# One engine program for three stages, choices stored in the order of experts, and four of six sums on TensorE

**Trace summary.** The page is one execution under the profiler, slowest core; times in us unless marked ns, Lnnn a source line. Parts: engine busy times, 40 slices in busy tenths (PEclk is TensorE's granted clock), DMA queues, the critical chain, the costliest instruction groups (busy, mean ns, idle before and its releaser), DMA issues. The chain is left out here.

```text
span 1139.4 us, 24827 instructions
## 1 busy us (share of the span) xinstructions
PE 988.0 (87%) x7200; PEld 920.2 (81%) x7201; DVE 721.9 (63%) x1944; ACT 608.3 (53%) x1545; POOL 600.1 (53%) x776
## 2 busy tenths in 40 slices
PE   5999999999999999999999978885999989989600
PEld 4888999999999999999999967765888888988500
DVE  3543445547657557658557575743787888787668
ACT  3555545455555545545545532132778777877612
POOL 1223443434655655565655676451666666666662
PEclk9999999999999999999999999988999999999955
DMA  5779655665556332232231284232566656655484
GB/s 158 216 200 228 182 170 148 175 183 157 178 186 204 122 92 86 66 113 70 63 120 54 90 294 130 72 120 68 160 172 182 177 162 176 184 171 156 123 360 155
DMA packets 153076, 174.40 MB, mean 153 GB/s; under 512 B 14229, under 2 KB 138396, under 8 KB 152864
## 3 DMA queue, kind: packets, MB, share of 16 engines
q1 hardware_dynamic: 142144, 148.04, 44.0%
q0 software_dynamic: 10848, 25.30, 6.2%
HBM read 102.45 MB, written 77.37 MB: 158 GB/s over the span
## 5 line engine op out<-in xcount | busy, mean ns | idle before, releaser
L848 POOL TENSOR_TENSOR fr_probs<-fr_probs,fr_causal 128x256 f32<-128x256 f32 x128 | 99.2, 775 | 320.2 <-ACT fr_probs L787 320.2
L783 ACT ACTIVATE fr_capped<-fr_ps_s 128x256 f32<-128x256 f32 x128 | 49.1, 384 | 218.8 <-PE fr_ps_s L657 218.8
L1547 POOL DMA_INDIRECT results<-ex_out,ex_number x130 | 128.8, 991 | 54.7 <-issue 54.7
L1133 DVE TENSOR_TENSOR fr_oT_lo<-fr_ps_oT,fr_oT_hi 128x256 fp32r<-128x256 f32 x128 | 54.2, 424 | 133.9 <-ACT fr_oT_hi L777 133.2
L840 POOL DMA_INDIRECT queues<-fr_rows,fr_place_i x96 | 98.2, 1023 | 32.1 <-issue 18.0
L857 POOL TENSOR_TENSOR fr_wo_lo<-fr_wo_raw,fr_wo_hi 128x256 fp32r<-128x256 f32 x128 | 93.2, 728 | 5.9 <-ACT fr_wo_hi L792 5.8
L832 POOL TENSOR_TENSOR fr_pairs<-fr_vT,fr_cT 128x256 f32<-128x256 f32 x128 | 82.4, 644 | 21.2 <-PE fr_ps_y L639 19.2
L638 PE MATMUL fr_ps_y<-fr_pairs,fr_toeplitz 128*128 128x256 f32 x256 | 80.0, 394 | 9.2 <-DVE fr_weighted L1145 6.9
L53 PE MATMUL fr_ps_acc<-fr_wo_hi,fr_oT_hi 128*128 128x256 f32 x256 | 82.4, 322 | 4.5 <-DVE fr_oT_lo L1133 4.0
L657 PE MATMUL fr_ps_s<-fr_qT,fr_kT 128*128 128x128 f32 x512 | 79.2, 277 | 4.2 <-ACT fr_qT L774 2.3
L900 DVE COPY fr_v<-fr_ps_qv 128x512 f32<-128x512 f32 x63 | 43.6, 692 | 61.8 <-PE fr_ps_qv L55 61.8
(11 more groups left out here) (259 smaller groups left out, 3348.7 us busy)
## 6 DMA issues: line engine op xcount, KB each, us to landing
queues<-filler SPq DMA_DIRECT2D x48, 516.0 KB, 5.7
ex_rows<-queues SPq DMA_DIRECT2D x65, 258.0 KB, 2.9
fr_wo_raw<-in_L_attn_w_out_dram SPq DMA_DIRECT2D x128, 128.0 KB, 2.1
fr_toeplitz<-padded_kernels SPq DMA_DIRECT2D x32, 512.0 KB, 4.7
results<-zero_row SPq DMA_DIRECT2D x24, 512.0 KB, 4.4
co_res<-results SPq DMA_DIRECT2D x8, 1536.0 KB, 17.6
ew_gate_up<-in_L_ffn_w_gate_dram SPq DMA_DIRECT2D x36, 176.0 KB
ew_gate_up<-in_L_ffn_w_up_dram SPq DMA_DIRECT2D x36, 176.0 KB
```

What stands on the lines that cost most here:

```text
L848: pool.tensor_tensor(half, half, causal[:].unsqueeze(1).broadcast_to([P, GB, N]), ALU.mult)\
L1133: dve.tensor_tensor(oT_lo[:], ps_oT[:, 0:T], oT_hi[:].bitcast(F32), ALU.subtract)\
L1547: pool.indirect_dma_start(results, bass.IndirectOffsetOnAxis(ap=number[h][:, a:a + 1], axis=0), out[h][a][:], None, bounds_check=results.s ...
```

**Old kernel.**

| view | PE | DVE | ACT | POOL |
|---|---|---|---|---|
| busy us in the whole span (share) | 988.0 (87%) | 721.9 (63%) | 608.3 (53%) | 600.1 (53%) |
| busy us of the 40 us from 900 to 940 | 36.91 | 32.52 | 31.11 | 25.52 |
| busy us of the 10 us from 1100 to 1110 | 0.00 | 9.76 | 1.28 | 8.16 |

**Computes.**

```python
x = _layernorm(x + attn(x))            # 16 heads of 128, soft cap 50, causal, a gate for each head
x = _layernorm(x + xattn(x))           # 16 kernels of length 256, by FFT in the reference
# the mixture: T = 2048 tokens, D = 256, E = 32 experts, F = 176, FS = 352
scores = softmax(x2d @ wg_router.T)
topk_w, topk_idx = top_k(scores, 6)
topk_w = topk_w / (sum(topk_w) + 1e-20)
# each expert takes its first C = 2 * (T * 6 // 32) = 768 tokens, the rest is dropped
ye = (silu(xe @ w_gate) * (xe @ w_up)) @ w_down          # for each expert
y = sum over the 6 choices of topk_w * ye[its expert, its place]
sh = (silu(x2d @ ws_gate) * (x2d @ ws_up)) @ ws_down
x = _layernorm(x + y + sh)             # float32 throughout
```

**Change tried.** All stages become one program for each engine in one block, so an engine goes on to the next stage when its own semaphores allow. The choices of a token are numbered by expert instead of by score (`sort_choices`), and the plan becomes five rows of 34 numbers. The 62 blocks of the first 31 experts are written out, with six row buffers, three output buffers and two sets of transposed rows; the pair of the last expert and any third blocks run in a loop. As column k of the choices needs no expert after 26 + k, each column (`results_in[:, :, k, :]`) is loaded into a buffer of its own as soon as SP gets there, behind the loop's loads. VectorE adds columns 0 and 1 to `base`, TensorE sums columns 2 to 5 in PSUM by products with the identity matrix, and VectorE adds that sum.

```diff
-                dve.tensor_tensor(top_shifted[:], top[:], top[:, :, 0:1].broadcast_to([P, GB, 8]), ALU.subtract)\
-                   .then_inc(shifted_ready, 1)
...
+        def sort_choices(g):
+
+            dve.wait_ge(member_ready, g + 1)
+            step(dve.tensor_tensor(ranked[:], member[:], from_last[:].unsqueeze(1).broadcast_to([P, GB, E]), ALU.mult))
+            for b in range(GB):
+                last = dve.max(by_expert[:, b, :], ranked[:, b, :])
+            step(last)
+            step(dve.tensor_tensor(one_hot[:], from_last[:].unsqueeze(1).unsqueeze(1).broadcast_to([P, GB, TOP_K, E]),
+                                   by_expert[:, :, 0:TOP_K].unsqueeze(3).broadcast_to([P, GB, TOP_K, E]), ALU.is_equal))
...
+            step(dve.tensor_tensor(picked[:], one_hot[:], expd[:].unsqueeze(2).broadcast_to([P, GB, TOP_K, E]), ALU.mult))
+            step(dve.tensor_reduce(top_expd[:].rearrange("p b k -> p (b k)"),
+                                   picked[:].rearrange("p b k e -> p (b k) e"), AX.X, ALU.add))
...
+            step(dve.tensor_tensor(table, counts[:].unsqueeze(1).broadcast_to([1, E, E]),
+                                   expert_no[0:1, :].unsqueeze(2).broadcast_to([1, E, E]), ALU.is_equal))
+            step(dve.tensor_tensor(named, table, expert_no[0:1, :].unsqueeze(1).broadcast_to([1, E, E]), ALU.mult))
+            step(dve.memset(listed[:], 0.0))
+            step(dve.tensor_reduce(listed[:, EXPERT, 0:E], named, AX.X, ALU.add))
...
+    def sync(sp):
...
+        for b in range(GB):
+            sp.wait_ge(rows_scattered[b], 16 * TOP_K * GROUPS)
+        extra = extra_count(sp)
+        first_in_loop = sp.value_load(plan[0:1, EXPERT, 0:1], min_val=0, max_val=E - 1)
+        for n in range(NB):
+            if n >= NROWS:
+                rows_freed(n - NROWS + 1)
+            t = at(n)
+            load_rows(t, (t.expert * PER_EXPERT_CAP + n % PER_EXPERT) * BLOCK)
...
+        with sp.Fori(0, extra + 1) as j:
...
+            rows_freed(freed)
+            for t, first_row in zip(in_loop(j), first_rows):
+                load_rows(t, first_row)
+            sp.wait_ge(hi_split, twice)
+            sp.wait_ge(lo_split, once)
+            sp.wait_ge(down_lo_split, twice)
+            weights.load(sp, LAST_W, e, weights.loaded[LAST_W])
...
+        for k in range(TOP_K - 1):
+            all_scattered(PER_EXPERT * (E - TOP_K + k + 1))
+            if k == 0:
+                sp.wait_ge(extra_landed, finished[0])
+            sp.dma_start(slots[k][:], results_in[:, :, k, :]).then_inc(slot_loaded[k], 16)
+        sp.wait_ge(extra_landed, finished[1])
+        for c in range(0, NPAIR, 2):
+            seqs = slice(2 * c, 2 * c + 4)
+            sp.dma_start(slots[TOP_K - 1][:, seqs, :], results_in[:, seqs, TOP_K - 1, :]).then_inc(last_loaded[c // 2], 16)
...
+        for n in range(NB):
+            sums(at(n), n % 2, banks_used=n >= 2)
+            if n + 2 < NB:
+                transpose_rows(at(n + 2), n % 2)
+            if n >= 1:
+                down(at(n - 1), (n - 1) % 2, first=n == 1)
...
+        for k in (TOP_K - 4, TOP_K - 3, TOP_K - 2):
+            pe.wait_ge(slot_loaded[k], 16)
+            for c in range(NPAIR):
...
+                pe.matmul(ps_sum[c], ident, flat(slots[k][:, of_pair(c), :]), start=k == TOP_K - 4, stop=False)
+        for c in range(NPAIR):
+            pe.wait_ge(last_loaded[c // 2], 16)
+            pe.matmul(ps_sum[c], ident, flat(slots[TOP_K - 1][:, of_pair(c), :]), start=False, stop=True)\
+              .then_inc(choices_in_psum, 1)
...
+        for k in range(TOP_K - 4):
+            dve.wait_ge(slot_loaded[k], 16)
+            for c in range(NPAIR):
+                if k >= 1:
+                    dve.wait_ge(base_added, (k - 1) * NPAIR + c + 1)
+                add_to_base(k, c).then_inc(base_added, 1)
...
+            dve.tensor_tensor(part, ps_sum[c], part, ALU.add).then_inc(total_ready, 1)
```

More of the change, by code:

```diff
@@ new lines, in front_stage @@
+    w_hi, w_lo = early.hi, early.lo
+    gate_w, up_w, down_w = shared.gate_w, shared.up_w, shared.down_w
+    x2T_again, silu, hidden = shared.x2T, shared.silu, shared.hidden
+    wo_raw = [s.sb(f"wo_raw{n}", [P, D]) for n in range(2)]
+    wo_hi, wo_lo = ([s.sb(f"wo_{part}{n}", [P, D], F32R) for n in range(2)] for part in ("hi", "lo"))
+    wg_hi, wg_lo = s.sb("wg_hi", [P, KB, H], F32R), s.sb("wg_lo", [P, KB, H], F32R)
+    wg_raw = s.sb("wg_raw", [P, KB, H])
+    xs = [s.sb(f"xs{n}", [P, GB, D]) for n in range(2)]
@@ new lines, in front_stage @@
+    member = s.sb("member", [P, GB, E])
+    earlier, ones = s.sb("earlier", [P, P]), s.sb("ones", [P, P])
+    before = s.sb("before", [P, B + 1, E])
+    place, over = s.sb("place", [P, GB, E]), s.sb("over", [P, GB, E])
+    place_k, place_i = s.sb("place_k", [P, GB, TOP_K]), s.sb("place_i", [P, 2, GB, TOP_K], U32)
+    tags = s.sb("tags", [P, B, TOP_K, 2])
+    rows = [s.sb(f"rows{n}", [P, TOP_K, W]) for n in range(GB)]
+    counts, listed = s.sb("counts", [1, E]), s.sb("listed", [1, 5, E + 2])
@@ new lines, in front_stage @@
+    is_last, is_extra, place_no = s.sb("is_last", [1, E + 2]), s.sb("is_extra", [1, E + 2]), s.sb("place_no", [1, E + 2])
+    N_EXTRA, EXPERT, ROW_A, ROW_B, FREED = range(5)
+    counts_sum, one_row = s.sb("counts_sum", [1, E]), s.sb("one_row", [1, E])
+    raw = [t[:].rearrange("p k w -> p (k w)")[:, 0:KB * CH] for t in rows] \
+        + [outT[:].rearrange("p a l b n -> p (a l b n)")]
+    ps_qv, ps_k, ps_s, ps_oT, ps_o, ps_acc, ps_y, ps_misc = (
+        s.ps(n, [P, 512]) for n in ("ps_qv", "ps_k", "ps_s", "ps_oT", "ps_o", "ps_acc", "ps_y", "ps_misc"))
@@ new lines, in front_stage, with columns @@
+    places_in_psum, places_read = s.sem("places_in_psum"), s.sem("places_read")
+    rows_ready, rows_scattered = ([s.sem(f"{name}{n}") for n in range(GB)]
+                                  for name in ("rows_ready", "rows_scattered"))
+    gu_in_psum, silu_ready, hidden_ready, down_in_psum, base_ready = (
+        s.sem(n) for n in ("gu_in_psum", "silu_ready", "hidden_ready", "down_in_psum", "base_ready"))
+    arena_free = k_in_psum
+    def columns(kind, hg):
+        at = kind * (H // HG) + hg
+        cols = slice(at * CH, (at + 1) * CH)
+        return w_in[:, :, cols], w_hi[:, :, cols], w_lo[:, :, cols]
@@ new lines, in front_stage, with raw_chunk, pieces_before @@
+    V0, Q0, K0, V1, Q1, K1, V2, Q2, K2, V3, Q3, K3 = range(12)
+    chunks = [columns(kind, hg) for hg in range(H // HG) for kind in (2, 0, 1)]
+    first_v, first_q, first_k = (V0, V1, V2, V3), (Q0, Q1, Q2, Q3), (K0, K1, K2, K3)
+    EARLY = 3
+    split_at = {0: V1, 1: Q1, 2: K1, 4: V2, 5: Q2, 6: K2, 8: V3, 9: Q3, 10: K3}
+    copies_at = (3, 7, 11, 12, 13, 14, 15, 16)
+    CPH = H // len(copies_at)
+    def raw_chunk(n):
+        return raw[n % NRAW].rearrange("p (k c) -> p k c", k=KB)
+    def pieces_before(n):
+        return min(GB + max(n - 1, 0) // 2, PIECES)
@@ new lines, in after_places, with in_frame @@
+    def after_places(n, at):
+        g = in_frame(n, at, 3)
+        if n == last_places:
+            return G - 1
+        return g if g != G - 1 else None
+    def in_frame(n, at, back):
+        g = n // H - back
+        return g if n % H == at and 0 <= g < G else None
+    units = [("gate_up", n) for n in range(NFB)]
+    for g in range(G):
+        more = range(NFB * (g + 1), min(NFB * (g + 2), G * NFB))
+        units += [("gate_up", n) for n in more[0:1]] + [("down", g)] + [("gate_up", n) for n in more[1:]]
@@ new lines, in front_stage @@
+    last_places = (G + 2) * H + 1
+    spread = ([NIT + n for n in (2, 3, 5)] + [NIT + 8 + n for n in (0, 1, 3, 4, 5, 7, 8, 9, 11, 12, 13, 15)]
+              + [NIT + 24 + n for n in (0, 1, 2)] + [last_places - 1] + [last_places + n for n in range(13)])
+    assert len(spread) == len(units) == 4 * G
+    units_at = {}
+    for n, unit in zip(spread, units):
+        units_at.setdefault(n, []).append(unit)
+    END = NIT + 3 * H + 4
+    x2T_loads_at = {}
+    for n, unit_list in units_at.items():
+        for kind, u in unit_list:
+            g = u // NFB + NXT
+            if kind == "gate_up" and u % NFB == NFB - 1 and g < G:
+                x2T_loads_at.setdefault(max(n, (g + 3) * H), []).append(g)
@@ new lines, in misc, with gate_up @@
+            if g is not None:
+                pe.wait_ge(x2T_ready, g + 1)
+                for b in range(GB):
+                    for k in range(KB):
+                        last = pe.matmul(ps_misc[:, b * E:(b + 1) * E], x2T[:, k, b * N:(b + 1) * N],
+                                         routerT[:, k, :], start=k == 0, stop=k == KB - 1, skip_group_check=True)
+                last.then_inc(logits_in_psum, 1)
+        def gate_up(u):
+            g, f = divmod(u, NFB)
+            at, size = FB[f]
+            if u == 0:
+                pe.wait_ge(shared_loaded, 16 * (2 + NFB))
+                pe.wait_ge(oT_lo_ready, NIT)
+            if f == 0:
```

(164 more changed lines are left out.)

2423 lines of the change are left out of this document (1110 added, 1313 removed).

**Effect.** Change in run time: -3.5%.

The changed kernel took 1101.53 us (median of 4 runs, 1099.19 to 1103.64) beside 1141.70 us of the kernel before on the same chip: a ratio of 0.9648, 95% interval 0.9624 to 0.9672.

What follows compares the result with a forecast made beforehand. Bounds: the seam between front and experts, TensorE inside the expert stage, and the tail. Sum: 1141 - 12 + 3 - 10 - 14 + 4 - 3 = about 1109 us; predicted 1108 us, range 1086 to 1126.

Steps and rivals of the forecast that it cites:

- The seam: Between front and experts: rows already scattered and no meeting of the engines take about 12 us off.
- The expert stage: TensorE inside the expert stage: only 22 us is idle; deeper buffers and products of the block before take about 10 us.
- The tail: After the experts: column loads in 1 KB pieces take 30 to 44 us and bind; 14 us off the 64 us.
- the sorting: Front stage, bounded by TensorE: six more VectorE steps in each of eight groups cost 4 us.
- the plan: End of the front stage: some twenty small VectorE steps between the last shared-FFN products give back perhaps 3 us.
- The merged start: Start of the kernel: merging should give about 3 us.
- The way to a slower kernel: Sorting stalls and plan cost time, 1 KB pieces and half-clock sums use up the tail's gain: about 1160 us; slower 0.06.

**Why the prediction was right, and which of its terms were wrong.**

The main cause of the measured gain is the expert stage: its 64 blocks went from 286.3 to 241.3 us, 45.0 us of a net 37.9 us in the profiled executions, because TensorE hardly pauses there any more. Products that started late cost 51.2 us in the kernel before and 11.0 us after; the largest part stood in front of the transpositions, which wait for the loads of rows: 23.3 us before, 0.3 us after, with six row buffers in place of two. Its blocks put back into a loop, with eight row and four output buffers, left the stage at 248.2 us; written out with a single set of transposed rows and four row buffers it took 306.2 us; written out with two output buffers instead of three, 326.0 us. So of the 45 us the written-out form is worth about 7 us (248.2 - 241.3, at the deeper buffers of that run), and the changed code needs its deep buffers for the rest. The shallow versions are even slower than the kernel before, so they do not show that depth alone would have given that kernel the gain. The forecast of 1108 us (1086 to 1126) held 1101.53 us, but by terms that were too small on both sides and cancelled; that it came so near is in part luck.

- **The seam, forecast at 12 us.** TensorE was to lose its wait for the first rows between front and experts. It was right in kind and nearly in size: a gap of 9.6 us fell to nothing.
- **The expert stage, forecast at 10 us; it gave 45.** The step that failed took TensorE's 8% of idle time, 22 us, as the most that could be won. A product shows 0.28 us in the trace while products follow each other by 0.114 us, so a pause of up to some 0.17 us is covered by the end of the product before and counts as busy. Counting says more: the stretch of 40 us held 302 products before and 350 after, at the granted clock of 1.00 in both. A block has 32 products; 32 x 0.114 = 3.65 us, against 4.47 us a block, left some 0.8 us in each of 64 blocks, over 50 us, to be won. The Trainium skill, "Trainium Kernel Development and Optimization", section "Best Practices", says to judge the distance to the limit by the share of peak arithmetic (MFU) and the busy share of weight loads, and not by the busy share of matmuls. The trace agrees in direction: weight loads were busy 35.37 of those 40 us before, 88%, where matmuls showed 92%, and both showed 40.00 after; the count of products, 302 of 350 or 86%, was still lower.
- **What the kernel before waited for.** The profile's own list of waits shows TensorE waiting for row loads 20 times, 14.5 us in all that count as idle, and in the kernel after not once; by the starts of the products it is the 23.3 us above. Another 20.7 us (2.7 us after) stood in front of the gate and up products, which wait for the high and low parts of the transposed rows, among others. Some 7 us of these came as one pause of about 1 us in every eighth block, once for each turn of the loop, which agrees with the 7 us for the form. What the other 13 us or so hang on was not tried on that kernel and stays open. Its ScalarE waited only 1.4 us for scatters, which speaks against the results and for the rows.
- **Where a buffer too few acts in the changed code.** It acts through an engine's fixed order. With two output buffers VectorE waited 56.4 us for scatters to land, and TensorE 46.1 us for the weight split behind it on VectorE; the kernel took 1181.18 us. With four row buffers SP came late to the loads of the weights, and the kernel took 1163.53 us. The granted clock fell with these pauses, to 0.98 and 0.96 over the stage, which is a part of both prices.
- **A first theory that fell.** The second set of transposed rows, with which a block is transposed two blocks ahead, looked like the reason. With one set, the rest unchanged, the kernel took 1098.17 us at a ratio of 0.9633, no slower.
- **The tail, forecast at 14 us; it gave 4.4.** The step that failed said that loading the columns binds and left TensorE's sums without a price. Its 30 to 44 us for the loads were right: six columns of 2.1 MB at 350 GB/s are 36 us. The sums are 32 products of 512 float32 columns at 0.86 us, 27.5 us, and started at 1058 us, when the third column had landed, at first at the half clock (0.50 in the stretch from 1050 to 1060 us). TensorE ran to 1088 us, while the loads were over soon after 1070 us. With half of these products left out, the tail was 9 us shorter, 50.8 against 59.8 us, and then the last load did stand in the chain.
- **The front stage, forecast at 4 us for the sorting and 3 us for the plan; from the first tokens of the router on it lost 19.4 us.** The kinds were right, the sizes were not. With the plan's numbers as constants the front stage was 8.3 us shorter: the plan's steps stand on VectorE between two products of the shared FFN, TensorE waited 5.97 us there, and the next four products ran at half speed. With the sorting done twice the front stage was 11.8 us longer, so the first pass costs about as much, an estimate. Together that is 20.1 us for a measured 19.4 us. That VectorE is busy only 468 of the first 800 us had suggested room. But the sorting stands in a chain, step after step: of the eight groups of tokens, the second to the sixth started 0.5 to 0.9 us further behind the one ahead than in the kernel before, the seventh 3.6 us and the last 2.4 us.
- **The merged start, forecast at 3 us.** With all stages in one block the first product starts at 3.69 instead of 4.94 us, 1.25 us less.
- **The way to a slower kernel, forecast at 1160 us.** It charged 24 us for the sorting and 6 us for the plan, and gave the tail nothing. Its costs in the front stage came true, the plan's in full and the sorting's for about half, and the tail gave only 4.4 us; it was the expert stage's 45 us that carried the result past them.

**What to carry to other kernels.**

Before you bound a gain by idle time, count the instructions of a full engine in a stretch and divide by their spacing: short pauses hide under the modelled ends of pipelined products. Give each ring of buffers a depth that covers the landing time of its transfer, and look at what stands behind the wait on an engine that works in order: one output buffer fewer cost 81 us here, while a whole set of transposed rows was worth nothing. Price every operation that moves to another engine by a row of the same type and size, and do not count on the idle share of an engine to hide short steps that stand in a chain in front of other work: the plan's cost 8.3 us here.

**What the runs showed of the hardware.**

A float32 product of 128 x 512 with the identity matrix took 0.86 us at the granted clock of 1.00, in two instructions, or 1.7 ns a column, against 0.114 us for a product of 256 columns with the parts in the rounded type, 0.45 ns a column: 3.8 times as much. The Trainium skill, "FP8 and Floating Point Precision", section "TensorE Precision Notes", gives four passes through the array for true float32. The trace agrees, with its factor of 3.8.

Loads of a column in pieces of 1 KB ran at 347 to 350 GB/s with the DMA share at 1.10, loads of whole rows in pieces of 6 KB before at 414 GB/s with a share of 1.01. The Trainium skill, "DMA: Bandwidth & Descriptors", section "Specifications", sets the least size for the full rate at 512 B. Here pieces of twice that, 6 KB apart, still came some 15% short, and the measurement decides. Whether their size or their distance does it was not tried.

After 16.39 us without a product TensorE's first four identity instructions took 3.75 us and later ones 1.88 us in the same form; the granted clock was 0.50 in the stretch from 1050 to 1060 us and 1.00 from 1070 us on. With the blocks in a loop, deep buffers and a clock of 1.00 over the expert stage, products that were not late (0.13 us or less behind the one ahead) followed each other by 0.1160 us on average, written-out ones by 0.1123 us. Over some 2,000 products that is the 7 us by which the stage was longer.
